# A macaron block on eight cores: another order of the first splits and normalisations, of attention's first maxima, of the last projection and of the last down products

## The edit

It has seven parts. In the first feed-forward block: GpSimd waits for VectorE's four normalisations before its first weight split; ScalarE normalises pair 2 before it rounds the first weights, and rounds the second weights later; VectorE makes all four plain copies before the low parts of pairs 1 to 3; the first unit's gate products take the high parts first and wait for the low parts after that, and the router product of pair 3 comes behind the first unit. In attention's front: the maxima of the first groups come behind earlier elements, and ScalarE's normalisation of the last four tiles comes one element earlier. In the last projection: the half products of the two last tiles move behind the last group's mixing, one ahead of its turn and one behind it, the router product moves behind the other half products, and 8 instead of 12 keep-warm matmuls follow. In the second feed-forward block: the first unit takes the high parts first, and in the last unit rounding and subtraction for the unit before come earlier and the down products take the high parts first.

```diff
+def product_highs_first(pe, out, w, x, highs, lows, count):
+    pe.wait_ge(highs, count)
+    for k, ((w_hi, w_lo), (x_hi, _)) in enumerate(zip(w, x)):
+        pe.matmul(out, w_hi, x_hi, start=(k == 0), stop=False)
+        pe.matmul(out, w_lo, x_hi, start=False, stop=False)
+    pe.wait_ge(lows, count)
+    for k, ((w_hi, _), (_, x_lo)) in enumerate(zip(w, x)):
+        mm = pe.matmul(out, w_hi, x_lo, start=False, stop=(k == len(w) - 1))
+    return mm
...
# first feed-forward block, TensorE
-            if c == 0 and m == 0:
-                pe.wait_ge(n.lo_done, EARLY_PAIRS)
...
+            if u == 0:
+                product_highs_first(pe, gate_ps[:, 0, :], gate_weight(0), tokens, n.hi_done, n.lo_done, EARLY_PAIRS
+                                    ).then_inc(gate_ready, 1)
...
-        rows_product(EARLY_PAIRS - 1)
         for u in range(UNITS_ALL):
             unit(u)
+            if u == 0:
+                rows_product(EARLY_PAIRS - 1)
...
# ScalarE
+        normalize(2)
         weights.round_on_scalar(act, "gate0")
-        for q in range(2):
-            normalize(q + 2)
-            high_parts(q)
+        high_parts(0)
+        normalize(3)
+        routes_out(0)
+        high_parts(1)
+        high_parts(2)
         weights.round_on_scalar(act, "up0")
-        for q in range(2, EARLY_PAIRS):
-            high_parts(q)
-            routes_out(q - 2)
-        for j in range(EARLY_PAIRS - 2, EARLY_PAIRS):
-            routes_out(j)
+        high_parts(3)
+        routes_out(1)
+        routes_out(2)
         weights.round_on_scalar(act, "late0")
...
+            if u == 0:
+                routes_out(EARLY_PAIRS - 1)
...
# GpSimd
+        pool.wait_ge(n.xn_done, 2 * PAIR_TILES)
         split("gate0")
         split("up0")
...
# VectorE
-        for q in range(2):
+        low_parts(0)
+        for q in range(2, EARLY_PAIRS):
+            copy_full(q)
+        for q in range(1, EARLY_PAIRS):
             low_parts(q)
-            copy_full(q + 2)
-        low_parts(2)
         look(1)
-        low_parts(3)
...
# attention
-MAXIMA_BEHIND = {("rows", 5): ((0, 0),), ("query", 2): ((0, 1),), ("query", 3): ((0, 2),), ("turn", 0): ((0, 3),),
+MAXIMA_BEHIND = {("query", 1): ((0, 0), (0, 1)), ("rows", 5): ((0, 2),), ("query", 2): ((0, 3),),
                  ("turn", 1): ((0, 4),), ("key", 6): ((1, 0),), ("query", 4): ((1, 2),)}
...
-            elif (g, st) == (FINISH_AT + 2, 2):
-                pe.wait_ge(projection.columns_done, QT + 1)
-                for i in range(QT, MINE_TILES):
-                    projection.product_on_tensor(pe, i, (0,), max_ps[:, 1, i % QT, :])
...
# ScalarE in attention's front: before it, normalize_on_scalar of the last four tiles
-            if (kind, i) == ("query", 2):
+            if (kind, i) == ("rows", 5):
...
# last projection and second feed-forward block, TensorE
-    WARM_BEHIND_PROJECTION = 6
+    WARM_BEHIND_PROJECTION = 4
...
+            if u == 0:
+                product_highs_first(pe, gate_ps[:, 0, 0:OWN], gate_weight(0), tokens, mine.hi_done, mine.lo_done,
+                                    BATCH + BATCH).then_inc(gate_ready, 1)
...
# in down(u)
+            if u == UNITS - 1:
+                pe.wait_ge(hidden_hi_done, u + 1)
+                for t in range(OWN // P):
+                    x_hi = hidden_hi[:, u % SPLIT_RING, t * P:(t + 1) * P]
+                    pe.matmul(out_ps[:, t, 0:DIM], x_hi, w_hi, start=False, stop=False)
+                    pe.matmul(out_ps[:, t, 0:DIM], x_hi, w_lo, start=False, stop=False)
+                pe.wait_ge(hidden_lo_done, u + 1)
+                for t in range(OWN // P):
+                    pe.matmul(out_ps[:, t, 0:DIM], hidden_lo[:, u % SPLIT_RING, t * P:(t + 1) * P], w_hi, start=False,
+                              stop=True).then_inc(out_ready, 1)
+                return
...
+        pe.wait_ge(project.columns_done, QT + 1)
+        project.product_on_tensor(pe, OWN_TILE, (0,), attn["max_ps"][:, 1, OWN_TILE % QT, :])
         turn_out(pe, LAST_GROUP)
-        rows_product(0, up_ps[:, 1, :])
+        project.product_on_tensor(pe, OTHER_TILE, (0,), attn["max_ps"][:, 1, OTHER_TILE % QT, :])
         pe.wait_ge(group_out, GROUPS)
...
             project.product_on_tensor(pe, i, (1,), attn["max_ps"][:, 1, i % QT, :])
+        rows_product(0, up_ps[:, 1, :])
         keep_warm(WARM_BEHIND_PROJECTION)
...
-        pe.wait_ge(mine.lo_done, BATCH + BATCH)
...
# ScalarE, and VectorE with unit(u) and low_part(u - 1) in the same way
         for u in range(UNITS):
+            if u == UNITS - 1:
+                round_hidden(u - 1)
             gate_tanh(u)
...
-            if u:
+            if 0 < u < UNITS - 1:
                 round_hidden(u - 1)
```

More of the change, by code:

```diff
@@ L715, in unit @@
                 pe.wait_ge(n.lo_done, JT)
-            product3(pe, gate_ps[:, u % 2, :], gate_weight(m), tokens).then_inc(gate_ready, 1)
+            if u == 0:
+                product_highs_first(pe, gate_ps[:, 0, :], gate_weight(0), tokens, n.hi_done, n.lo_done, EARLY_PAIRS
+                                    ).then_inc(gate_ready, 1)
+            else:
+                product3(pe, gate_ps[:, u % 2, :], gate_weight(m), tokens).then_inc(gate_ready, 1)
             if m < FT:
@@ L2214, in unit @@
                 pe.wait_ge(gated_done, u - 1)
-            product3(pe, gate_ps[:, u % 2, 0:OWN], gate_weight(u), tokens).then_inc(gate_ready, 1)
+            if u == 0:
+                product_highs_first(pe, gate_ps[:, 0, 0:OWN], gate_weight(0), tokens, mine.hi_done, mine.lo_done,
+                                    BATCH + BATCH).then_inc(gate_ready, 1)
+            else:
+                product3(pe, gate_ps[:, u % 2, 0:OWN], gate_weight(u), tokens).then_inc(gate_ready, 1)
             if u < FT:
@@ L2231, in down @@
             piece = (u if u < FT else u - FT + 12) // 2
-            pe.wait_ge(hidden_lo_done, u + 1)
             at = slice(u % 2 * DIM, (u % 2 + 1) * DIM)
             w_hi, w_lo = weights.late_hi(piece)[:, at], weights.late_lo(piece)[:, at]
+            if u == UNITS - 1:
[9 more added lines that the diff above has]
+                return
+            pe.wait_ge(hidden_lo_done, u + 1)
             for t in range(OWN // P):
@@ L2238, in down @@
                 pe.matmul(out_ps[:, t, 0:DIM], x_hi, w_lo, start=False, stop=False)
[L2239 to L2243, removed]
+                out = pe.matmul(out_ps[:, t, 0:DIM], x_lo, w_hi, start=False, stop=False)
+            out.then_inc(down_done, 1)
         def keep_warm(products):
@@ L2296, in routes_out @@
                            ).then_inc(rows_out, 1)
-        routes_out(0, up_ps[:, 1, :])
         for i in SECOND_BATCH:
             project.copy_on_scalar(act, i + QT - 1, project.columns[:, i % QT, 1, :], mix_ps[:, OTHER_TILE - i, 0:P])
+        routes_out(0, up_ps[:, 1, :])
         act.wait_ge(mine.turned, BATCH + 3)
@@ L2440, in _ @@
         for u in range(UNITS):
+            if u == UNITS - 1:
+                low_part(u - 1)
             unit(u)
-            if u:
+            if 0 < u < UNITS - 1:
                 low_part(u - 1)
```

## The computation

```python
x = x + 0.5 * ffn(layernorm(x))
x = x + attention(layernorm(x))      # 16 heads of 16 features, LoRA on q, k, v, o
x = x + 0.5 * ffn(layernorm(x))

def ffn(h):                          # the same weights both times
    # router: two products with 64 keys, top 8 of each, top 8 of their 64 sums
    experts = silu(h . down_embed[idx]) * softmax(scores) @ up_embed[idx]
    mlp = silu(h @ gate_w) * (h @ up_w) @ down_w
    return mlp + experts
```

## Where the time went without the edit

| | |
|---|---|
| median of 3 executions | 404.78 us (404.02 to 405.45) |
| the profiled execution, its own time | 402.93 us |
| its span, on the slowest core (core 4) | 401.1 us (cores 396.4 to 401.1) |
| mean granted clock of the cores | 0.982 to 0.991 |
| busy: TensorE / VectorE / ScalarE / GpSimd | 95% / 70% / 45% / 30% |
| TensorE busy from 0 to 24.5 us | 17.21 us of 24.50 |
| TensorE busy from 24.5 to 236 us (first feed-forward) | 210.35 us of 211.50 |
| TensorE busy from 236 to 252 us (attention's front) | 14.03 us of 16.00 |
| TensorE busy from 364 to 371.4 us (last projection) | 5.73 us of 7.40 |
| TensorE busy from 371.4 to 401.1 us (second feed-forward) | 25.79 us of 29.70 |

### One profiled run, no edit

One profiled execution on the slowest core, in us unless ns is written; L12 is line 12 of the kernel. 1 busy time (PEld: TensorE's weight loads), 2 busy tenths in 40 slices (PEclk: granted clock), 3 DMA queues, 4 the chain that ended last, 5 costly groups with the idle time before them and its releaser, 6 DMA issues.

```text
span 401.1 us, 7744 instructions; the slowest of 8 cores (396.4 to 401.1 us)
## 1 busy us (share of the span) xinstructions
PE 380.6 (95%) x2900; PEld 323.3 (81%) x2900; DVE 282.7 (70%) x622; ACT 181.9 (45%) x387; POOL 122.3 (30%) x171
## 2 busy tenths in 40 slices
PE   7689999999999999999999998799999999998996
PEld 6677898988898878988899996567777777776895
DVE  2679999887688977898854767756665556344785
ACT  1555666323243232333233536444665667762332
POOL 0459761041001325004201008003426424872320
PEclk9699999999999999999999999999999999999999
DMA  7910231043000100001215039670660003210000
GB/s 198 288 28 27 55 112 31 0 134 130 2 0 3 52 2 10 18 1 54 95 64 191 21 99 244 217 261 4 212 210 2 2 2 96 82 38 1 2 2 28
DMA packets 17622, 30.23 MB, mean 75 GB/s; under 512 B 1968, under 2 KB 9520, under 8 KB 17584
## 3 DMA queue, kind: packets, MB, share of 16 engines
q1 hardware_dynamic: 14720, 20.82, 16.7%
q10 hardware_dynamic: 2672, 8.39, 6.3%
q0 software_dynamic: 192, 0.52, 0.5%
HBM read 18.98 MB, written 10.75 MB: 74 GB/s over the span
## 4 chain that ended last, share of the span: by engine, by line
PE 79%; DVE 11%; DMA 4%; issue 2%; ACT 2%; POOL 1%; SPq 0%; DVEq 0%; ACTq 0%
PE front_ps L1801 6%; PE ffn_gate_ps L49 6%; PE ffn_gate_ps L51 6%; PE ffn_gate_ps L50 6%; PE ffn_out_ps L751 5%; PE ffn_out_ps L752 5%; PE ffn_out_ps L753 5%; PE front_ps L1836 5%; PE ffn_up_ps L51 4%; PE ffn_up_ps L49 4%; PE ffn_up_ps L50 4%; DMA k_stack<-wide_blocks 3%; DVE maxima L2009 2%; DMA x_sb<-in_x 2%; PE front_ps L1695 2%
## 5 line engine op out<-in xcount | busy, mean ns | idle before, releaser
L849 ACT ACTIVATE ffn_tanh<-ffn_gate_ps 128x512 f32<-128x512 f32 x48 | 28.7, 598 | 109.5 <-PE ffn_gate_ps L51 109.5
L1098 DVE SCALAR_TENSOR_TENSOR ffn_gated<-ffn_tanh,ffn_gate_ps 128x512 f32<-128x512 f32 x48 | 32.8, 684 | 34.2 <-ACT ffn_tanh L849 34.1
L751 PE MATMUL ffn_out_ps<-block,ffn_hidden_hi 128*128 128x256 f32 x192 | 55.5, 289 | 0.1
L1918 ACT ACTIVATE probs<-front_ps 128x480 f32<-128x480 f32 (+1 forms) x96 | 46.5, 525 | 17.4 <-PE front_ps L1801 15.6
L753 PE MATMUL ffn_out_ps<-block,ffn_hidden_lo 128*128 128x256 f32 x192 | 53.6, 279 | 0.0
L752 PE MATMUL ffn_out_ps<-block,ffn_hidden_hi 128*128 128x256 f32 x192 | 53.6, 279 | 0.0
L2009 DVE TENSOR_REDUCE maxima<-max_ps 128x2 f32<-128x1024 f32 x32 | 38.8, 1221 | 15.5 <-PE max_ps L1749 15.1
L1089 DVE TENSOR_TENSOR ffn_hidden_lo<-ffn_hidden,ffn_hidden_hi 128x512 fp32r<-128x512 f32 x48 | 39.7, 826 | 0.1
L931 POOL TENSOR_TENSOR ffn_mix<-ffn_row_exp,ffn_expo 128x512 f32<-128x512 f32 x16 | 16.4, 1045 | 76.1 <-DVE ffn_row_exp L1064 76.0
L751 PEld LDWEIGHTS ffn_out_ps<-block,ffn_hidden_hi 128*128 128x128 f32 x192 | 36.0, 188 | 2.3 <-issue 1.0
L752 PEld LDWEIGHTS ffn_out_ps<-block,ffn_hidden_hi 128*128 128x128 f32 x192 | 36.1, 188 | 0.9
(11 more groups left out here) (330 smaller groups left out, 980.7 us busy)
## 6 DMA issues: line engine op xcount, KB each, us to landing
k_stack<-x_sb SPq DMA_DIRECT2D x12, 256.0 KB, 2.4
k_stack<-wide_blocks SPq DMA_DIRECT2D x12, 256.0 KB, 7.4
x_sb<-in_x SPq DMA_DIRECT2D x4, 512.0 KB, 9.0
k_stack<-v_rows SPq DMA_DIRECT2D x4, 512.0 KB, 5.7
x<-x_sb SPq DMA_DIRECT2D x4, 512.0 KB, 3.7
wide_blocks<-k_stack SPq DMA_DIRECT2D x1, 2048.0 KB, 9.0
k_pack<-k_stack ACTq DMA_DIRECT2D x1, 2048.0 KB, 12.1
ffn_xhi<-k_stack ACTq DMA_DIRECT2D x1, 2048.0 KB, 9.0
```

Source lines behind the costliest of these rows:

```text
L751: pe.matmul(out_tile(tt), x_hi, w_hi, start=False, stop=False)
L1098: v.scalar_tensor_tensor(out=gated[:, :], in0=tanh[:, u % 2, :], scalar=1.0, in1=gate_ps[:, u % 2, :], op0=ALU.add, op1=ALU.mult).then_inc ...
L1918: act.activation(probs[:, step % PROBS, j, 0:width, :], score_ps[:, n % RING, 0:width * QUERIES].rearrange("p (i q) -> p i q", i=width), A ...
```

## A guess before measuring

The prediction took TensorE to bound the kernel, at 95% of the span. Its terms 1.8 + 1.0 + 0.3 + 0.4 + 0.6 summed to 4.1 us, from 404.8 to 400.7 us, range 398.6 to 403.2.

## Timing with the edit

New time over old: 0.9877, so faster.

| | before | after |
|---|---|---|
| median | 405.12 us of 4 executions (404.02 to 406.42) | 400.62 us of 4 (400.26 to 401.31) |
| ratio | | 0.9877, 95% interval 0.9835 to 0.9918 |
| profiled execution, its own time | 402.93 us | 400.26 us |
| its span, slowest core | 401.1 us | 398.5 us (core 0; cores 395.3 to 398.5) |
| mean granted clock of the cores | 0.982 to 0.991 | 0.979 to 0.987 |

What follows compares the result with a forecast made beforehand.

Steps and rivals of the forecast that it cites:

- The start: First feed-forward block: with GpSimd's split held back, the second pair is ready near 14.0 instead of 15.8; net about 1.8 us.
- the end: Last projection and second feed-forward block: three gains where TensorE waits, of 0.3, 0.4 and 0.6 us.
- The collision: Start: GpSimd's split and VectorE's normalisations get in each other's way; four take 3.41 us, should take about 1.5.
- The held split: Start: GpSimd's first split held back; both held splits (2.35 us each) run late, first up products at about 23.1.
- Attention's front: Before the first scores: maxima begin about 1.4 us earlier, a new short wait takes some back; 1.0 us counted.
- The last projection: End of attention: the own tile's half projection moves into a gap before the last turn; 0.3 us.
- the first unit of the last block: Second feed-forward block: its high products fit into the 1.02 us wait for low parts; 0.4 us.
- The last down products: Kernel's end: the last two waited 0.71 us and then again; earlier rounding and highs first give 0.6 us.
- The rival: Start and attention: late held splits, second delayed 2 us more, early maxima block value products; 406.5 us; slower: 0.04.

## Review

### Why the prediction was right in its sum, and wrong in its terms

The changed kernel took 400.62 us, 4.5 less than the 405.12 before it (ratio 0.9877, 0.9835 to 0.9918); 400.7 was forecast. The main cause is that TensorE, which bounds the kernel, waits less at its start and at its end. Kernels with a part of the change each, timed on one chip where the kernel before took 405.65 us, show it:

| kernel | time, us (executions) | ratio to before | mean core's span, us |
|---|---|---|---|
| before | 405.65 (19) | | 400.05 |
| GpSimd's wait alone | 403.66 (10) | 0.9965 (0.9935 to 0.9994) | 399.24 |
| the whole first feed-forward part | 403.08 (10) | 0.9941 (0.9905 to 0.9977) | 397.89 |
| that, the last projection and the second block | 400.91 (4) | 0.9897 (0.9848 to 0.9947) | 396.42 |
| that and attention's new front, without the wait line | 399.12 (5) | 0.9861 (0.9812 to 0.9911) | 395.54 |

In the mean core's span, which is steadier than the slowest core's, the start is worth 2.2 us, the end 1.5 and the front 0.9, each give or take 0.3 us by the scatter of the executions. By stages of the traces it is 1.5, 1.9 and 0.5 us, with 0.1 us more in the middle: 4.0 in sum. The forecast had 1.8, 1.3 and 1.0.

**The start, forecast 1.8 us.** On core 4, whose rows the forecast used, the stretch from the last step of the variances to the first down product fell by 2.8 us, from 22.5 to 19.7. The forecast had the second of the two weight splits run from 20.7 to 23.1 us and the up products wait for it; it ran from 19.76 to 22.15, and they began at 22.23. On the mean core it was only 1.5 us, from 21.1 to 19.6. The step that failed here is the reading of one core as the kernel: the forecast took the 3.41 us of VectorE's four normalisations for what every core pays, and five of the eight cores had 1.38 us already, since ScalarE's rounding released their split 0.3 to 2.7 us behind the start of the fourth normalisation.

**The collision, forecast as the reason.** On the three cores where GpSimd's split started within 0.07 us of the fourth normalisation, that one took 2.44 to 2.52 us instead of 0.41 and ended 0.15 us behind the split; the three before it took 0.41, and the split itself 2.34 to 2.36 us, no longer than elsewhere. The wait added alone took this away on all cores, and 0.8 us from the start of the mean core (403.66 us, ratio 0.9965, 0.9935 to 0.9994). By the Trainium skill, "SBUF — State Buffer", section "Who interferes with whom", VectorE in a mode that uses two ports and GpSimd share a pair of ports as an exclusive lock, and who comes first keeps it for the whole instruction; this trace agrees, with 2.34 us for the split and a whole split's wait for the normalisation. On core 7 the split started 0.34 us behind the fourth normalisation, and both kept their usual time. On core 2 the record has the normalisation 0.03 us ahead of the split, and still it waited, so starts that close do not tell who came first.

**The held split, credited to the wait.** Without the wait line the changed kernel took 399.12 us (0.9861, 0.9812 to 0.9911) and no normalisation was longer than 0.41 us. GpSimd waited 3.03 us with its first split for ScalarE's rounding, which the change puts behind one more normalisation. The order does it, and the wait line is idle.

**Attention's front, forecast 1.0 us.** To the first scores it was 2.0 us, twice the forecast. The forecast counted waits alone. On core 4, TensorE's idle time there fell by 1.2 us, from 2.78 to 1.57, and its busy time for the same number of products by 0.8, from 16.17 to 15.39. And the forecast ended there. It said nothing of what the earlier work triggers: ScalarE issues the 2 MB load of the second key pack 2.5 us earlier, counted from the front's first instruction, beside small stores of a key element that the copy of a later one waits for. The slowest of these stores took 11.1 us instead of 8.9 on the mean core, and TensorE's gap at this place was 3.33 us instead of 0.87. With the load moved behind that copy the slowest store took 8.8 us beside 10.3, the gap was 1.31 us instead of 2.42, and the kernel took 398.56 us beside 399.70 on the same chip; that difference lies inside the intervals (0.9825 to 0.9894 and 0.9853 to 0.9923), one core still had a gap of 3.37 us with no load beside its stores, and waits of up to 2.0 us for the pack itself appear. From the front's start to the last scores it is 126.2 us on the mean of four kernels with the old front and 125.7 on three with the new: of the 2.0 us some 1.5 are given back. TensorE's gap was 0.70 to 0.92 us on the mean core of the four and 2.4 to 3.3 on that of the three; moving the load took away 1.1 us of that.

By the Trainium skill, "DMA: Bandwidth & Descriptors", section "Queues, rings and completion order", the queues of two issuing engines run on the same 16 DMA engines, which take turns between them packet by packet; the trace agrees as far as it goes, the DMA engines of core 4 after being busy all the time from 249 to 252 us.

**The clock behind it.** The granted clock falls behind the first scores in both kernels, and it is tempting to put that down to the new gap. In the windows of core 4 after (busy us of each engine, then granted clock, DMA share, GB/s):

```profile
core 4: us, PE busy (x) PEld busy (x) DVE busy (x) ACT busy (x) POOL busy (x), PEclk, DMA share, GB/s
249.00:252.00 3.00, 1.21 (x11) 0.82 (x10) 0.00 (x0) 0.00 (x0) 0.02 (x1) 1.00 1.00 271
252.00:262.00 10.00, 7.33 (x27) 5.78 (x28) 5.89 (x7) 4.22 (x8) 0.00 (x0) 0.66 0.85 318
262.00:285.00 23.00, 21.90 (x255) 17.34 (x253) 16.64 (x29) 13.50 (x32) 5.54 (x10) 1.00 0.31 103
```

TensorE worked 1.21 of 3 us, and in the next 10 the clock was 0.66 of full, a mix of its levels of 2.4 and 1.2 GHz. But the fall does not hang on this gap. With the second pack's load later, core 4 had a gap of 0.70 us and still the 0.66, behind 1.81 us of work in the same 3 us; and with the wait line alone, where the gap was 0.70 us on every core, the mean core had 5.97 us at half clock behind its first scores. After the change the mean core had 7.68 us at half clock behind the first scores, before it 4.27. But that is in part a matter of where the stages are cut: in the kernel before another 1.7 us at half clock lay in the front, and none did after. Front and attention together had 6.8 us at half clock on the mean of the four kernels with the old front and 7.0 on the three with the new, so the clock did not take the front's gain. What it costs can be estimated: over the 48 cores of six profiles (two kernels timed later on a second chip are not among them) the time from first to last scores follows 101.6 + 0.39 x (us at half clock) + 0.92 x (us of TensorE idle), to 0.2 us. That is a fit, not an experiment. What the front is worth in the end is open: 0.5 us by the stages of the traces, 0.9 by the mean core, 1.8 by the medians of the kernels with and without it, whose intervals overlap.

**The last projection, forecast 0.3 us.** It was 1.07. The forecast had the own tile's half products move into a gap before the last turn, and they did: a wait of 0.52 us before that turn is gone. But it gave nothing for the place that all four half products (1.13 us) left. They had stood ahead of the last mixing, and with them gone it followed the scores without a wait, so they had covered none there: from last scores to the end of the mixing 2.29 us became 1.22. The stretch from there up to the first unit of the last block was 0.45 us shorter still (forecast 0.4 for that unit), not longer, although the half products now stand in it: the keep-warm matmuls there, 8 instead of 12, took 1.89 us instead of 2.75.

**The last down products, forecast 0.6 us.** 0.36. The 0.71 us wait is gone, and TensorE's last product started 0.57 us sooner after the block's first (26.05 us instead of 26.62), as forecast. The step that failed is behind it: with the high parts of both tiles first, the first tile's sum is complete only one product before the second's. VectorE's first result step started 0.03 us ahead of TensorE's last product on core 4 before and 0.20 behind it after, and 0.21 us were given back. The forecast also had the last two down products wait once each; the trace shows one wait, of 0.71.

**The spread of the cores, not forecast.** The time is that of the slowest core. The cores that collided were three of the four slowest of the profiled execution (cores 4, 6 and 2, with 401.1, 400.7 and 399.8 us). Yet a smaller spread is no settled part of the gain. On the chip where both kernels ran in turn the mean core's span fell by 4.4 us, nearly all of the 4.5 between the medians (404.18 and 399.70), and the slowest core's distance to it from 2.7 to 2.4. On the other chip it was 3.4 us before and 1.7 in the changed kernel without the wait line; there it was 2.6 with the wait alone and 3.2 with the first feed-forward part alone, both without a collision. That the collision makes the spread is not shown.

So the sum was right in part by luck. Two terms were too small (the last projection by 0.8 us, and the front to its first scores by 1.0), two too large (the start by 0.3, the last down products by 0.2), and a loss that the forecast did not see, 1.5 us in attention, took back more than the front had brought beyond its forecast. The rival, 406.5 us with early maxima blocking the value products, did not come about in that form, but it pointed to the right part: the earlier front cost something behind it.

### What to carry to other kernels

Read a suspected collision on every core before giving it a price: a race of two engines by tenths of a microsecond is lost on some cores and won on others, and the slowest core decides. Ask what moved work had covered at its old place, and not only what gap waits for it at the new one. When a stage becomes shorter, list the transfers that its end or its middle issues: each now starts earlier, and a large load can delay the small stores that the next step waits for. A wait added to keep two engines apart is worth a run without it, as the order of a third engine may do the same. One profiled execution can put over 1 us into the wrong stage: take a stage's change from several profiles of each kind, and a gain in spread from kernels timed in turn on one chip.

### What the runs showed of the hardware

A VectorE normalisation of 128x256 float32 took 0.41 us alone, and 2.44 to 2.52 us when GpSimd's split of 128x1024 (2.34 to 2.36 us) started within 0.07 us of it; it ended 0.15 us after the split. When the split started 0.34 us behind it, it kept 0.41 us. VectorE's copies out of a PSUM bank kept 0.68 to 0.69 us beside a split. The slowest of three stores of 256 KB took 8.9 us on the mean core when a load of 2 MB was issued on another queue 8.8 us behind their first issue, and 11.1 us (up to 12.7) when it was issued 6.3 us behind it. On one core with little to do for TensorE (1.21 us of work in 3 us) a mean granted clock of 0.66 followed for 10 us; on another run's core the same 0.66 followed 1.81 us of work in 3.
